# Cross-attention and feed-forward block: TensorE's tail path placed first in the code, opening loads reordered, gate products moved between two steps

### What is the reference?

```python
# x (16,100,512), ctx (16,361,512), mask (16,361): True = masked. 16 heads of 32.
def attention(x, ctx, valid):                     # wq..wg are 512x512
    xn = rmsnorm(x, norm_w)
    q, k, v = xn @ wq.T, ctx @ wk.T, ctx @ wv.T   # split in heads
    attn = nan_to_num(softmax(where(valid, q k^T * scale, -inf)))
    return sigmoid(xn @ wg.T) * ((attn v) @ wo.T)

def ffn(x):
    thought = layer_norm(x)[:, -1, :] @ agg_w + agg_b          # (16, 512)
    for _ in range(4):
        t = gelu(layer_norm(thought) @ d1_w + d1_b)            # 512 -> 2048
        thought = thought + (t @ d2_w + d2_b)
    broadcast = (thought @ bc_w + bc_b)[:, None, :]
    return layer_norm(x + sigmoid(x @ gate_w + gate_b) * broadcast)

x = x + attention(_layernorm(x), ctx, ~mask)
x = x + ffn(_layernorm(x))
```

### What does the change do?

1. On TensorE alone the tail path becomes the body of the first `If` (on `seen < 1`) and the full path the `Else`; the code of the steps and the output is made a function and put at the end of both bodies. The other engines' branches stay.
2. The opening loads are issued before the load engine's branch. The context (tail layout) goes first, then the key weights in two halves of 256 columns with a semaphore each, then vecs, identity, the first x rows, wq and pick. The full path loads its own context over it.
3. `HEAT` is 12 instead of 6.
4. In the steps of group 3 five gate products that stood between the norm of the third thought step and the last one's transpose are done later: one before the broadcast projection `bc`, one before its transpose, three behind that.

```diff
-HEAT = 6
+HEAT = 12
@@ sync engine
             sp.dma_start(mask_any[:, :], a["mask"][:, 0:HEAD_ROWS]).then_inc(mask_loaded, 16)
-            load_w("wk", wk)
+            load_ctx(tail, 0)
+            for h in range(2):
+                cols = slice(h * D // 2, (h + 1) * D // 2)
+                sp.dma_start(wk[:, :, cols], a["wk"][:, :, cols]).then_inc(w_loaded[f"wk{h}"], 16)
+            sp.dma_start(vecs[:, :, :], a["vecs"]).then_inc(vecs_loaded, 16)
+            sp.dma_start(ident[:, :], a["ident"]).then_inc(ident_loaded, 16)
+            for b in range(GB):
+                load_x(b, 1, x_first_loaded[b])
+            load_w("wq", a_raw)
+            sp.dma_start(pick[:, :], a["pick"]).then_inc(pick_loaded, 16)
 
             def attend(geo):
-                load_ctx(geo, 0)
-                for b in range(GB):
-                    load_x(b, 1, x_first_loaded[b])
-                sp.dma_start(ident[:, :], a["ident"]).then_inc(ident_loaded, 16)
-                load_w("wq", a_raw)
-                sp.dma_start(vecs[:, :, :], a["vecs"]).then_inc(vecs_loaded, 16)
-                sp.dma_start(pick[:, :], a["pick"]).then_inc(pick_loaded, 16)
+                if geo.full:
+                    sp.wait_ge(ctx_loaded, 16)
+                    load_ctx(geo, 0)
                 load_mask_row(geo)
                 load_rest(geo)
@@ project_k
-                        [(w_loaded["wk"], 16), (ctx_loaded, 16 * i + 16)], first, last, bank)
+                        [(w_loaded["wk0" if m < KD // 2 else "wk1"], 16), (ctx_loaded, 16 * (i + (2 if geo.full else 1)))], first, last, bank)
@@ tensor engine
-            branch(pe, tail_part, full_part)
-            pe.wait_ge(filled, 2)
+            def steps_and_output():
+                pe.wait_ge(filled, 2)
...
+                later = {2: 19, 3: 14}
@@ think(s), n = 2 + s // 2
-                    gate_products(n, 19, 4)
+                    gate_products(n, later[n], 4)
...
-                    gate_products(n, 23, 2)
+                    gate_products(n, later[n] + 4, 2)
...
-                    gate_products(n, 25, 3)
+                    gate_products(n, later[n] + 6, 3)
...
                 if s == STEPS - 1:
-                    gate_products(3, 28, 4)
+                    gate_products(3, 23, 4)
                     return
                 if half == 0:
...
                     spread_var(s + 2)
-                    gate_products(n, 7, 12)
+                    gate_products(n, 7, later[n] - 7)
@@ after the steps
             pe.transpose(ps_pt[:, 1, 0:P], thought, ident[:, :]).then_inc(tht_done, 1)
-            gate_products(3, 32, 4)
+            gate_products(3, 27, 5)
...
-            gate_products(3, 36, 3)
+            gate_products(3, 32, 4)
             pe.wait_ge(up_kept, 2 * STEPS + 1)
             pe.transpose(ps_pv[:, 0:P], hid[:, 0:P], ident[:, :]).then_inc(bc_done, 1)
-            gate_products(3, 39, 9)
+            gate_products(3, 36, 12)
...
+            pe.wait_ge(flag_set, 1)
+            seen = pe.value_load(flag[0:1, 0:1], min_val=0, max_val=1)
+            with pe.If(seen < 1):
+                tail_part()
+                steps_and_output()
+            with pe.Else():
+                full_part()
+                steps_and_output()
```

More of the change, by code:

```diff
@@ L232, in xattn_ffn @@
                              "mask_row_loaded", "row_loaded", "pick_loaded"))
-        w_loaded = {n: sem(f"{n}_loaded") for n in ("wq", "wk", "wg", "wv", "wo", "fg", "agg", "bc", "d1", "d2")}
+        w_loaded = {n: sem(f"{n}_loaded") for n in ("wq", "wk0", "wk1", "wg", "wv", "wo", "fg", "agg", "bc", "d1", "d2")}
         last_row_loaded, bias_row_loaded, out_row_loaded = (
@@ L848, in full_part @@
                     gate(0, m)
-            branch(pe, tail_part, full_part)
-            pe.wait_ge(filled, 2)
[L854 to L873, removed]
-                    for k in range(KD):
[L875 to L905, removed]
-                    gate_products(n, 19, 4)
[L908 to L916, removed]
-                    gate_products(n, 23, 2)
[L918 to L926, removed]
-                    gate_products(n, 25, 3)
[L929 to L940, removed]
-                    gate_products(3, 28, 4)
[L942 to L947, removed]
-                    gate_products(n, 7, 12)
[L949 to L954, removed]
@@ L957, in _ @@
[L957 to L969, removed]
@@ L970, in _ @@
[L970 to L980, removed]
-            gate_products(3, 32, 4)
-            pe.wait_ge(w_loaded["bc"], 16)
-            pe.wait_ge(tht_ready, STEPS + 2)
@@ L984, in _ @@
-            in_strips(ps_s[:, 0, :], [(th_t[:, k, :], bc[:, k, :]) for k in range(KD)]).then_inc(up_done, 1)
-            gate_products(3, 36, 3)
-            pe.wait_ge(up_kept, 2 * STEPS + 1)
-            pe.transpose(ps_pv[:, 0:P], hid[:, 0:P], ident[:, :]).then_inc(bc_done, 1)
-            gate_products(3, 39, 9)
-            def back(g, s):
-                i = GB * g + s
-                pe.wait_ge(lifted, i + 1)
-                if not is_first(g):
-                    pe.wait_ge(out_ready, i - GB + 1)
-                for k in range(KD):
-                    t = pe.transpose(back_bank[s][0:L, k * P:(k + 1) * P], lift[:, s, k, :], ident[:, :])
-                t.then_inc(back_done, 1)
@@ L1001, in _, with gate_products, turn_thought, spread_mean @@
-            each_out(pe, back)
+            def steps_and_output():
+                pe.wait_ge(filled, 2)
+                parts_of_gate = 3 * KD
+                later = {2: 19, 3: 14}
+                def gate_products(n, first, count):
+                    for i in range(first, first + count):
+                        m, j = divmod(i, parts_of_gate)
+                        if j == 0:
+                            pe.wait_ge(kept["fg"], KD * n + m - 1)
+                            pe.wait_ge(tr2_used, GB * n + GB)
+                        lhs, rhs = in_parts(fg_h, fg_l, *x2_parts(n), m)[j]
+                        mm = pe.matmul(ps_mm[m % 2][:, 0:GL], lhs, rhs, start=(j == 0), stop=(j == parts_of_gate - 1))
+                        if j == parts_of_gate - 1:
+                            mm.then_inc(done["fg"], 1)
+                def turn_thought(i):
+                    wait_apart("pe", pe, th_normed, i + 1)
+                    if i:
+                        t = pe.transpose(ps_pt[:, 1, 0:P], normed_strips, ident[:, :])
+                    else:
+                        for k in range(KD):
+                            t = pe.transpose(ps_pt[:, 1, k * 32:k * 32 + B], th_norm[:, k * P:(k + 1) * P],
+                                             ident[0:B, 0:B])
+                    t.then_inc(tht_done, 1)
+                def spread_mean(i):
+                    pe.wait_ge(th_mv_made, i + 1)
+                    pe.matmul(mean_all, spread, th_mv[:, 0:1], start=True, stop=True).then_inc(th_mean_done, 1)
+                def spread_var(i):
+                    pe.wait_ge(th_spread_made, i)
+                    pe.matmul(var_all, spread, th_spread[:, :], start=True, stop=True).then_inc(th_var_done, 1)
+                def in_strips(bank, parts):
+                    for n, (t, w) in enumerate(parts):
+                        for j in range(KD):
+                            mm = pe.matmul(bank[32 * j:32 * j + 32, 0:P], t, w[:, j * P:(j + 1) * P], start=(n == 0),
+                                           stop=(n == len(parts) - 1))
+                    return mm
+                def think(s):
+                    n, half = 2 + s // 2, s % 2
+                    turn_thought(s + 1)
+                    if half == 0:
+                        turn_x2(n, 0)
+                        turn_x2(n, 1)
+                    else:
+                        gate_products(n, later[n], 4)
+                    pe.wait_ge(tht_ready, s + 2)
+                    for k in range(KD):
+                        for j in range(FJ):
+                            mm = pe.matmul(ps_s[32 * j:32 * j + 32, 0, :], th_t[:, k, :], d1[:, k, j * D:(j + 1) * D],
+                                           start=(k == 0), stop=(k == KD - 1))
+                    mm.then_inc(up_done, 1)
+                    if half == 0:
+                        turn_x2(n, 2)
+                    else:
+                        gate_products(n, later[n] + 4, 2)
+                    for h in range(2):
+                        pe.wait_ge(up_kept, 2 * s + h + 1)
+                        for i in range(2):
+                            t = pe.transpose(hid_bank[h][:, i * P:(i + 1) * P],
+                                             hid[:, (2 * h + i) * P:(2 * h + i + 1) * P], ident[:, :])
+                        t.then_inc(upt_done, 1)
+                    if half == 0:
+                        turn_x2(n, 3)
+                    else:
+                        gate_products(n, later[n] + 6, 3)
+                    pe.wait_ge(w_loaded["d2"], 32)
+                    if s:
+                        pe.wait_ge(th_ready, s + 1)
```

(63 more changed lines are left out.)

### What did one profiled run look like?

How to read it: one execution, slowest core, us unless ns; L and a number is a source line. 1 busy time by engine, 2 the same in 40 slices (tenths; PEclk the granted TensorE clock), 3 DMA queues, 4 the chain that set the end, 5 groups by cost and what they waited for, 6 DMA issues and landing times.

```text
span 396.6 us, 8758 instructions
## 1 busy us (share of the span) xinstructions
PE 349.4 (88%) x3391; PEld 286.4 (72%) x3392; DVE 259.0 (65%) x530; ACT 178.7 (45%) x384; POOL 116.6 (29%) x125
## 2 busy tenths in 40 slices
PE   1999989999999999999999999889998999984541
PEld 0687877799789789888779988789866676672320
DVE  1767889307899344999462988957156544128996
ACT  1375654641654431465441356631231222239892
POOL 1320634071434030243321242712000100008784
PEclk9999999999999999999999999999999999996555
DMA  7964040000020000020000003082880000001333
GB/s 229 339 173 107 2 182 2 1 2 2 0 76 2 2 1 0 0 74 0 0 0 2 2 0 107 2 345 86 301 346 3 2 2 2 30 14 43 88 98 104
DMA packets 7173, 27.48 MB, mean 69 GB/s; under 512 B 1286, under 2 KB 1670, under 8 KB 5598
## 3 DMA queue, kind: packets, MB, share of 16 engines
q1 hardware_dynamic: 7134, 26.96, 19.8%
HBM read 23.65 MB, written 3.28 MB: 68 GB/s over the span
## 4 chain that ended last, share of the span: by engine, by line
PE 51%; DVE 17%; ACT 12%; issue 12%; POOL 3%; DMA 2%; SPq 1%; DVEq 1%; ACTq 0%; POOLq 0%
PE ps_mm L493 29%; PE ps_mm L864 4%; PE ps_heads L937 4%; PE ps_heads L627 3%; PE ps_heads L911 3%; DVE kv_arena L1514 3%; DVE probs_t L1512 3%; DVE probs_t L1522 2%; ACT c_arena L1347 2%; ACT kv_arena L1113 2%; ACT kv_arena L1070 2%; PE ps_pv L641 2%; ACT kv_arena L1104 2%; DVE kv_arena L1886 2%; PE ps_heads L613 1%
## 5 line engine op out<-in xcount | busy, mean ns | idle before, releaser
L1947 POOL TENSOR_TENSOR kv_arena<-kv_arena,probs_t 100x720 f32<-100x720 f32 x32 | 45.6, 1426 | 76.8 <-DVE probs_t L1527 75.6
L1104 ACT ACTIVATE kv_arena<-kv_arena 100x720 f32<-100x720 f32 x32 | 25.6, 800 | 62.1 <-DVE kv_arena L1514 62.1
L493 PE MATMUL ps_mm<-c_arena,wkv_arena 128*128 128x360 f32 x128 | 43.6, 479 | 0.0
L1915 POOL TENSOR_TENSOR ctx_l<-c_arena,ctx_h 128x384 fp32r<-128x384 f32 (+5 forms) x24 | 16.0, 692 | 56.6 <-ACT ctx_h L1081 56.6
L493 PEld LDWEIGHTS ps_mm<-c_arena,wkv_arena 128*128 128x128 f32 x128 | 23.4, 194 | 11.3 <-issue 1.6
L1512 DVE TENSOR_REDUCE probs_t<-ps_heads 100x8 f32<-100x720 f32 x32 | 28.9, 902 | 3.7 <-PE ps_heads L613 3.6
L1522 DVE TENSOR_REDUCE probs_t<-kv_arena 100x8 f32<-100x720 f32 x32 | 28.7, 897 | 4.0 <-ACT kv_arena L1104 4.0
L1040 ACT ACTIVATE t_arena<-ps_mm,half_gate_b 128x400 f32<-128x400 f32 x16 | 9.5, 593 | 45.8 <-PE ps_mm L864 26.2
L1514 DVE TENSOR_TENSOR kv_arena<-ps_heads,probs_t 100x720 f32<-100x720 f32 x32 | 29.0, 908 | 1.1
L1535 DVE SCALAR_TENSOR_TENSOR t_arena<-t_arena,ps_mm 128x400 f32<-128x400 f32 x16 | 9.1, 570 | 30.2 <-PE ps_mm L493 30.2
L627 PE MATMUL ps_heads<-ident,kv_arena 100*90 100x100 f32 x256 | 27.4, 249 | 0.8 <-DVE kv_arena L1514 0.4
(11 more groups left out here) (206 smaller groups left out, 866.9 us busy)
## 6 DMA issues: line engine op xcount, KB each, us to landing
w_arena<-in_d SPq DMA_DIRECT2D x2, 2048.0 KB, 8.5
kv_arena<-in_d SPq DMA_DIRECT2D x2, 2048.0 KB, 11.5
out<-kv_arena SPq DMA_DIRECT2D x16, 200.0 KB
c_arena<-in_ctx_tail SPq DMA_DIRECT2D x4, 720.0 KB, 4.8
x<-in_x SPq DMA_DIRECT2D x1, 2400.0 KB
wkv_arena<-in_wk SPq DMA_DIRECT2D x1, 1024.0 KB, 5.2
a_arena<-in_wq SPq DMA_DIRECT2D x1, 1024.0 KB, 10.2
stage<-in_wv SPq DMA_DIRECT2D x1, 1024.0 KB, 10.1
```

Of the source, the lines that this page charges most:

```text
L493: mm = pe.matmul(ps_mm[bank][0:rows, 0:cols], lhs, rhs, start=(n == 0), stop=(n == len(mats) - 1))
L1104: act.activation(w, w, ACT.Exp, scale=SCALE).then_inc(raised, 1)
L1915: s = pool.tensor_tensor(low, raw, high.bitcast(F32), ALU.subtract)
L1947: pool.tensor_tensor(w, w, inv, ALU.mult).then_inc(divided, 1)
```

### How fast was the old version?

| | |
|---|---|
| median of 3 runs | 398.64 us (398.63 to 399.04) |
| profiled execution | 398.43 us, span 396.6 us |
| TensorE matmul busy | 349.4 us, 88% |
| VectorE / ScalarE / GpSimd busy | 259.0 / 178.7 / 116.6 us |
| chain that ended last | PE 51%, DVE 17%, ACT 12%, issue 12% |
| granted TensorE clock | 1.00 up to 360 us, 0.50 to 0.52 after |

### What was expected?

TensorE, busy 88% from the first query product, was taken to carry the opening's 2 us to the end; with 0 to -0.1 from the steps the sum was -2.0, 396.6 us. Predicted: 396.7 us, 8 in 10 between 395.8 and 398.0.

### Faster or slower?

The edit cost 0.55% of the run time.

The changed kernel takes 401.12 us (median of 7 runs, 399.95 to 402.18) against 398.64 us before (7 runs, 398.23 to 399.64): ratio 1.0055, 95% interval 1.0038 to 1.0072. It is slower by about half a per cent, where 0.5% faster was forecast.

The account below looks back on a forecast made before the run.

Parts of the forecast that it names:

- the opening's gain of 2 us: Opening: first query product moves from 23.21 to about 21.2 us, and the 2 us are carried to the end.
- moving five gate products would cost nothing: Last thought step: about -0.9 us ahead of the turned thought, given back behind it, net 0 to -0.1 us.
- The first term: Last step, ahead of the turned thought: five products of 0.19 us each are moved away, about -0.9 us.
- keep pace: Opening loads: x 1.5 to 2 us before 10.69, wq likewise; context plus key weights in by 8.5 us.
- a smaller loss: Opening loads: 1 KB pieces of wk, or the queues, delay x and wq, leaving 1 us of gain.
- 4 of the 5.32 us: Before TensorE's first heating product: its jump to the tail path costs 4 us; as a fall-through, heating starts near 4.6.
- the 0.3 foreseen: Opening key products: their 5.73 us may shrink by 0.3.
- TensorE's 88%: From the first query product on: TensorE is busy 88%, so the opening's 2 us carry to the end.
- The rival that was named: Before heating: idle time is instruction fetching, not spared; twelve cold products put key products 1.5 to 2.5 us later, 400.5 us; slower 0.06.

### Why was the prediction wrong?

**The cause of the outcome.** Two steps of the prediction failed: that the opening's gain of 2 us would come and last, and that moving five gate products would cost nothing. The changed kernel's profiled span is 1.6 us longer (398.2 against 396.6 us), where 2.0 us less were forecast. The opening gave nothing: the first query product started at 23.20 us, before at 23.21, because x and wq did not land earlier. The moved products cost 1.1 us, because ScalarE's copy of the bc product came to stand behind a tanh whose last input was now issued late. Another 0.4 us went in the stretch up to the transpose of the last row, where four small loads were issued more slowly (2.59 instead of 1.72 us).

1. *Moved gate products: +1.1 us in the trace, 400.48 against 398.65 us (ratio 1.0052) when they alone are moved in the kernel before.* The prediction took 0.9 us off ahead of the last step's turned thought and gave it back behind, net 0 to -0.1. The first term was right: the turned thought came 0.8 us earlier. The step that failed is the one that counted only TensorE's time behind it. ScalarE works in program order, and its tanh of gate tile 2 is written ahead of its copy of the bc product. Before, the tile's last product was issued ahead of bc, so the tanh ran while bc was computed (351.65 us) and the copy at 352.69. Now four products, that last one among them, follow bc: the tanh waits until 353.43, the copy until 353.92, TensorE waits 0.85 us for it before bc's transpose, and all of the output stage hangs on that. With ScalarE's tanh put behind the copy, TensorE's program untouched, the stage from the turned thought to bc's transpose shrank from 14.81 to 13.79 us and the time from 401.95 to 400.37 us. What then remained was 0.2 us above the kernel before in the steps: the products as such gave nothing.

2. *The loads did not keep pace: this is the step that took the opening's 2 us.* The prediction had x arrive 1.5 to 2 us before 10.69 us and wq likewise, because they are issued earlier. x was used at 11.71 and wq at 18.57 us, and the second half of the key weights, foreseen by 8.5 us, landed at about 9.3. TensorE, nearly 2 us ahead with its key products, had then to wait for normalised rows (0.82 and 1.01 us), and VectorE's and ScalarE's chain from x and wq to the query products ended at about 23.1 us as before. The key weights in halves made part of this: with the gate products at their old places, joining the halves brought the query products from 23.32 to 22.50 us, and the excess over the kernel before from 1.7 to 0.7 us (medians; ratio 1.0054 to 1.0015, on two chips). The prediction had named this as a smaller loss that would leave 1 us of gain. The halves held the load queue for 1.34 us where the whole load held it for 0.43, and in the same stretch, 3 to 8 us, the DMA engines moved 334 instead of 369 GB/s; how much each of the two costs is not shown. The other part is that an earlier issue alone bought no earlier landing. With the whole load x was issued 1.6 us and wq 2.5 us earlier than before, and they still came at the same times as before (x used at 10.65 against 10.69 us, wq landed at about 17.8 us both times), while the DMA engines were busy for 0.96 of the time from 3 to 8 us and without a break from 8 to 17 us.

3. *Path order and heating: right at the front, lost behind.* The prediction took 4 of the 5.32 us in which TensorE waits for nothing visible, ahead of its first product, for its jump. That held: heating started at 4.36 us, the key products at 8.92 (foreseen near 4.6 and 9.1), and the first eight ran in 5.00 instead of 5.73 us, a larger gain than the 0.3 foreseen. But with the loads as before, path order and heating alone brought the first query product forward by only 0.94 us, because wq's parts and the last key tile, not TensorE's start, set it. Nor was it carried to the end, as the prediction assumed from TensorE's 88%: the time was 399.41 us against 398.76 (1.0012, interval 0.9999 to 1.0025). Two late losses show in that trace: the load queue took 2.85 instead of 1.72 us to issue four small loads ahead of the last row, which ate the early start, and TensorE stopped for 0.7 us, from one product's start to the next, with nothing to wait for in the last down products. The changed kernel has the first of these losses (2.59 us) and not the second.

**The rival that was named** (idle time before heating that is instruction loading, and that the new order does not spare) did not occur: heating started 4.4 us earlier. The first half of it is borne out. In the two kernels that jump over the full path, the DMA records have a packet of 16 KB of instructions moving from 5.42 us to 6.9 us, and TensorE's first weight load follows at 8.33; in the six executions with the new order no such packet moves before 24 us. So the traces put the idle time down to the loading of instructions, and the new order spares it. The slower time came by another way.

**Why executions of the changed kernel scatter** (399.95 to 402.18 us, before 398.23 to 399.64) is explained for one of them. A second profile of the same code, of 402.99 us, shows TensorE's granted clock at 0.50, its lower level of 1.2 GHz, from about 18 to 21 and 291 to 294 us. Each time TensorE had been waiting just before, for normalised rows (busy 1.08 of 3 us) or for the last row. Four key products took 4.30 instead of 2.61 us. In the first profile the clock stayed at 1.00, behind waits of the same kind that were up to 0.7 us shorter. So running ahead of the data turned into idle time that is sometimes also throttled. The Trainium skill, TensorE: Matmul & The Clock Gate, Part 1, calls the throttled state the default one, from which activity releases the engine; the two traces agree in that the clock fell only behind stretches of little work, and here such a stretch did not always bring it down.

**What stays open.** The two late losses of the new order point to instruction loading as well. When TensorE's program alone is changed, the 16 KB packets move at other times, so they are taken to be TensorE's. In all six executions with the new order one of them starts within 0.02 us of the one slow issue among the four small loads (at 274.83 us, for example, where that issue takes 1.54 us and its neighbours 0.42); in the two executions without it none moves between 266 and 283 us, and the four issues take 1.72 us, against 2.59 to 2.96 us. The stop in the down products falls after the same 119th product in the three kernels that show it, 1.4 to 1.6 us after the end of such a packet. With the five gate products moved as well, the packet came earlier, at 342 to 344 us, and there was no stop. Since the kernel before has a packet at nearly the same place (347.61 us) and no stop, and since no run changed the code's place alone, the cause of both is likely but not shown. Not settled either is how the 1.8 us by which the median rises when only the gate products are moved divide: the one trace assigns 1.1 to them, and 0.6 to a clock that reached its full level later (13.59 against 12.33 us).

### What carries over to other kernels?

Before moving filler work on one engine, follow its consumer: on the engine that drains it, look at what stands next in its program order. A filler tile whose last product slips behind a critical product takes that product's drain with it.

An engine's earlier start is worth only what the slowest input chain of the next stage allows. Check when each input can land, and not only when it is issued: while the DMA engines are busy without a break, loads issued earlier wait longer, and cutting a load ahead of them into short runs costs them time. Remember also that time won and spent waiting can cost clock.

Moving one engine's code changes when its instructions are loaded. Look through the whole trace of the new order for stops with nothing to wait for, not only at the place that was meant.

### What did the runs show of the hardware?

- A 1 MB load in runs of 8 KB for each partition took the load queue 0.43 us to issue; as two loads in runs of 1 KB it took 1.34 us (the page's packets under 2 KB: 1,670 before, 2,710 after). The Trainium skill, DMA: Bandwidth & Descriptors, "Why small descriptors are slow (HBM only)", gives a fixed overhead for each packet of about 3 cycles beside one for each 32 bytes, 3 to 32 cycles at 1 KB. By that rule the transfer itself would slow by an estimated tenth at most. The traces agree: from 3 to 8 us, with the DMA engines about equally busy (0.98 and 0.96), 334 GB/s were moved with the halves and 369 with the whole load. The time at the queue comes on top, and which of the two delayed x and wq more is not shown.
- TensorE's jump over a long path body to the other cost about 4.4 us at this place (heating at 8.74 us, at 4.36 when the code falls through). Nothing to wait for is shown, but a 16 KB packet of instructions moved from 5.42 to 6.86 us, and the first weight load followed at 8.33; without the jump there is no such packet.
- In six of six executions with the new order, the issue of a small load that started within 0.02 us of such a packet took 1.3 to 1.7 us; its neighbours took 0.3 to 0.4.
- With the DMA engines busy throughout, wq issued 2.5 us earlier (5.04 against 7.54 us) landed at the same time, about 17.8 us.
- TensorE's full clock, 2.4 GHz, was granted at 8.36 us with twelve heating products and at 12.33 us before. With it ahead of the key products, which start at 8.92 and 10.87 us, the first eight of them took 5.00 instead of 5.73 us.
- A granted clock of 0.50 in the middle of the kernel, lasting some 3 us, in some executions of one and the same program and not in others.
